# Four encoder layers in a software pipeline: the down products ahead of the turn of the second norm

## What was changed

In TensorE's slot the call that does the 16 down products of item k-3 stands ahead of the turn of the second norm of item k-2 instead of behind it. The fill and the tail of the pipeline, and the order on the other engines, stay as they are.

```diff
                 attend(t - 1, k - 1, (g - 1) % GROUPS)
                 project(t, k, g, layer_of(l, k, 0))
                 turn_attention(t - 1, k - 1, (g - 1) % GROUPS)
+                down(t - 3, k - 3, (g - 3) % GROUPS, layer_of(l, k, 3))
                 turn_norm2(t - 2, k - 2, (g - 2) % GROUPS)
-                down(t - 3, k - 3, (g - 3) % GROUPS, layer_of(l, k, 3))
                 output(t - 1, k - 1, (g - 1) % GROUPS, layer_of(l, k, 1))
                 up(t - 2, k - 2, (g - 2) % GROUPS, layer_of(l, k, 2))
```

## What the kernel has to compute

```python
h = layernorm(x, ln1_s, ln1_b)
q, k, v = h @ Wq + bq, h @ Wk + bk, h @ Wv + bv
attn = linear_attention(elu(q) + 1, elu(k) + 1, v)
x = x + (attn @ Wo + bo)                            # residual 1
h = layernorm(x, ln2_s, ln2_b)
x = x + relu(h @ W1 + b1) @ W2 + b2                 # up, down, residual 2
```

## The kernel as it stood

| | us |
|---|---|
| median of 3 runs | 679.33 (678.42 to 679.89) |
| profiled execution, its own time | 681.28 |
| its span | 679.5 |
| TensorE matmul busy | 576.6 (85%) |
| TensorE matmul busy from 500 to 520 us | 19.25 of 20, granted clock 1.00 |
| VectorE busy | 436.4 (64%) |
| ScalarE busy | 247.8 (36%) |
| GpSimd busy | 312.2 (46%) |

### Its profile

One profiled execution on the slowest core, in us unless ns is written; L12 is line 12 of the kernel. 1 busy time (PEld: TensorE's weight loads), 2 busy tenths in 40 slices (PEclk: granted clock), 3 DMA queues, 4 the chain that ended last, 5 costly groups with the idle time before them and its releaser, 6 DMA issues.

```text
span 679.5 us, 13005 instructions
## 1 busy us (share of the span) xinstructions
PE 576.6 (85%) x4715; PEld 472.8 (70%) x4715; DVE 436.4 (64%) x1330; ACT 247.8 (36%) x472; POOL 312.2 (46%) x313
## 2 busy tenths in 40 slices
PE   6988887579988888889899777899999999999881
PEld 5767654578977887788885666676667766677650
DVE  4589788953434333433434876778888788887793
ACT  3143254003223222322333134334444344445754
POOL 4766103876666666566552342323332223423431
PEclk9999897769999999989999979699999999999996
DMA  8980001227767776776717900000100000000001
GB/s 294 414 322 21 21 24 28 54 68 240 260 213 216 254 228 211 223 248 196 238 59 270 360 1 1 13 2 6 32 12 4 15 27 4 15 17 1 1 0 62
DMA packets 29568, 79.45 MB, mean 117 GB/s; under 512 B 7104, under 2 KB 12096, under 8 KB 29264
## 3 DMA queue, kind: packets, MB, share of 16 engines
q1 hardware_dynamic: 23088, 65.66, 27.2%
q0 software_dynamic: 6432, 13.16, 7.3%
HBM read 62.57 MB, written 16.25 MB: 116 GB/s over the span
## 4 chain that ended last, share of the span: by engine, by line
PE 58%; DVE 25%; issue 10%; ACT 3%; another core or an unknown queue 2%; POOL 1%; DMA 0%; DVEq 0%; ACTq 0%; SPq 0%; POOLq 0%
PE bank L814 12%; PE bank L1002 9%; PE bank L990 8%; PE bank L824 8%; DVE stats L267 3%; DVE arena L306 2%; PE bank L966 2%; PE bank L893 2%; PE bank L573 2%; DVE hidden L1864 2%; PE bank L808 2%; DVE mv L271 1%; ACT hidden L1249 1%; PE bank L918 1%
## 5 line engine op out<-in xcount | busy, mean ns | idle before, releaser
L282 POOL TENSOR_TENSOR rstd<-veps,minus_half 128x4 f32<-128x4 f32 x52 | 53.9, 1037 | 227.3 <-DVE veps L275 221.7
L814 PE MATMUL bank<-hidden,ring 128*128 128x160 f32 x768 | 118.6, 304 | 1.9 <-DVE hidden L1852 1.8
L814 PEld LDWEIGHTS bank<-hidden,ring 128*128 128x128 f32 x768 | 109.2, 194 | 2.7 <-DVE hidden L1852 2.2
L1864 DVE TENSOR_TENSOR hidden<-bank,hidden 128x480 f32<-128x480 f32 x64 | 41.9, 654 | 105.6 <-issue 57.8
L1482 POOL DMA_INDIRECT returned_rows<-x1t,scatter_all x80 | 79.7, 996 | 55.0 <-PE bank L814 25.0
L824 PE MATMUL bank<-hidden,ring 128*128 128x160 f32 x384 | 66.3, 309 | 26.0 <-DVE hidden L1864 18.2
L824 PEld LDWEIGHTS bank<-hidden,ring 128*128 128x128 f32 x384 | 55.6, 192 | 32.7 <-DVE hidden L1864 22.4
L1249 ACT ACTIVATE hidden<-bank 128x480 f32<-128x480 f32 x64 | 37.2, 581 | 96.9 <-remote 44.0
L1475 POOL DMA_INDIRECT arena<-dispatch_rows,gather_all x50 | 53.1, 1061 | 33.3 <-DVE scatter_all L1810 14.1
L1314 ACT ACTIVATE arena<-bank,layer_cols 128x512 f32<-128x512 f32 x64 | 43.8, 687 | 60.6 <-PE bank L990 60.6
L1002 PE MATMUL bank<-ring,arena 128*128 128x128 f32 x512 | 60.0, 275 | 1.4 <-issue 1.4
(11 more groups left out here) (234 smaller groups left out, 1076.1 us busy)
## 6 DMA issues: line engine op xcount, KB each, us to landing
ring<-in_ew SPq DMA_DIRECT2D x64, 576.0 KB
returned_rows<-zeros SPq DMA_DIRECT2D x16, 512.0 KB, 15.2
arena<-returned_rows SPq DMA_DIRECT2D x6, 512.0 KB, 13.7
hidden<-returned_rows SPq DMA_DIRECT2D x4, 512.0 KB
ring<-returned_rows SPq DMA_DIRECT2D x4, 512.0 KB
ring<-in_l1w SPq DMA_DIRECT2D x8, 256.0 KB, 2.6
returned_rows<-x1t,scatter_all POOLq DMA_INDIRECT x80
shared<-in_xr SPq DMA_DIRECT2D x1, 1024.0 KB, 8.1
```

What stands on the lines that cost most here:

```text
L282: pool.tensor_tensor(rstd[:, s, :], veps[:, s, :], minus_half[:], ALU.pow).then_inc(sem(f"rstd{which}_ready"), 1)
L814: mm = pe.matmul(bank[2 * (n % 2) + part][:, CAP * f:CAP * f + CAP], ring[:, n % RING, P * (FB * part + f):P * (FB * part + f) + P], E["xt ...
L1864: v.tensor_tensor(E["prod"][:, n % 2, :], bank[2 * (n % 2)][:, 0:FB * CAP], E["silu"][:, n % 2, :], ALU.mult).then_inc(sem("prod_g_ready"), 1)
```

## A guess before measuring

The prediction took TensorE to pace the layers at 14.2 us a slot, the loop growing to about 16.3 us through late residual 2. Twelve slots add 25.2 us, the last 0.3: 679.3 + 25.5 gives 704.8, predicted 705 us, between 699 and 711.

## Timing with the edit

Run time went up by 4.2%.

The changed kernel takes 708.72 us (median of 10 runs, 707.14 to 711.86), the kernel before 679.75 us beside it. The ratio is 1.0417, with a 95% interval of 1.0394 to 1.0441: 4.2% slower, some 29 us in the medians. The instructions are the same, and the profiled span grew by 27.5 us, from 679.5 to 707.0 us.

The account below looks back on a forecast made before the run.

Parts of the forecast that it names:

- That the line exists: ScalarE: second norm's columns, then exponential of the keys; VectorE: key features, then residual 2, so residual 2 starts 2.1 us late.
- no slack in front of the next slot's turn of the first norm: On TensorE, that turn started 0.05 us behind the apply, so the delay is not won back within a slot.
- The size of the delay: Residual 2 on VectorE starts at 517.1, 2.1 us late; twelve slots hand it on, 25.2 us; loop about 16.3 us.
- the short wait that the change removes: TensorE's wait for normalised rows ahead of the second norm's turn, about 0.3 us; down products end that much earlier.
- 25.2 + 0.3 us: Twelve slots hand on 2.1 us each, 25.2 us; the last, with no next first norm, some 0.3 us.
- The other side: Exponential not held up, or VectorE makes up 2.1 us: 13 x 0.3 = 4 us saved, about 675.5 us; faster 0.04.

## Afterwards

### Why the forecast of a slowdown was right, and where it was off

**The main cause.** The changed kernel took 708.72 us beside 679.75 us. The forecast had residual 2 held up by a line of instructions on two engines, and that is what the runs show. Residual 2 (the addition that closes a layer) of the oldest item in the slot stands on VectorE behind the key features, these wait for the exponential of the keys, and that stands on ScalarE behind the columns of the second norm. The change made TensorE turn the second norm 3.1 us later, counted from the start of the turn of the attention (4.01 us behind it, 519.29 to 523.30, in place of 0.89 us), and that made residual 2 later, though its own input, the down products, came earlier. These are the rows of before that this is counted from, the turn of the attention and the down products:
```profile
509.81 0.60 PE L893 MATMUL bank<-consts,arena 128*128 128x128 f32 x4
...
511.19 3.74 PE L1002 MATMUL bank<-ring,arena 128*128 128x128 f32 x32
```
On another chip, with ScalarE's two instructions (the columns of the second norm and the exponential) swapped and TensorE's new order kept, the kernel took 684.23 us beside 683.01 us for the kernel before. With residual 2 and the statistics put ahead of the key features on VectorE instead, it took 684.09 us. So either swap alone removes the slowdown of 4.2% (what is left of it, 0.1 or 0.2%, is within the noise), and that line is its cause. The reverse holds too: with TensorE's old order and only the exponential made later, the time rose to 751.03 us there.

**That the line exists** was read from the instructions of one slot before, and it was right. The Trainium skill says in "PSUM — Partial Sum Buffer", section "Engine vs sequencer instructions", that the queues of ScalarE, VectorE and GpSimd are strictly first in, first out. The trace of the changed kernel agrees: VectorE idled 2.94 us ahead of the key features, and for the last 2 us of that the down products, which residual 2 reads, had ended.

**That there is no slack in front of the next slot's turn of the first norm** was right. Before, it had started 0.05 us behind the end of the apply that it needs. After the change TensorE waits 1.54 us there.

**The size of the delay, forecast at 2.1 us in each of twelve slots, was too large.** The traces give 1.65 us at full clock: 15.88 us a slot, measured with extra matmuls in TensorE's new wait, which kept the clock up (see below), less 14.23 us before. That makes 19.8 us in place of 25.2. From the start of the turn of the attention to the start of residual 2 it took 5.15 us before (509.81 to 514.96) and 6.78 us after (519.29 to 526.07); the forecast had made 7.3 us of the latter. Most of the 0.5 us between these two lies on TensorE. The forecast let the down products end only 0.3 us earlier, by the short wait that the change removes, and so had the turn of the second norm end 5.0 us behind the start of the turn of the attention. But they also pass that turn itself: they start 0.44 us behind the start of the turn of the attention (519.29 to 519.73) in place of 1.38 us (509.81 to 511.19), so they end 0.94 us earlier, and the turn behind them has ended after 4.61 us (519.29 to 523.90). Adding the busy times of the three groups of matmuls (0.60 + 3.74 + 0.66 = 5.00 us) gives the same excess, as in the rows each group starts before the one ahead of it has ended. The other 0.1 us is of that kind too: residual 2 starts 0.61 us behind the start of the key features, not 0.68 us. To place an instruction, starts have to be subtracted, not durations added.

**The clock was missing from the sum.** The forecast took the matmuls of the loop at the speed of before. In the changed kernel, five of twelve slots have a stretch of low clock behind TensorE's new wait of 1.5 us, and each is 1.5 to 1.7 us longer for it. With 1.5 us of matmuls that nobody reads put in that wait the clock stayed at 1.00 in the whole loop, the slots lost 8.2 us in the profile, and the ratio to the kernel before was 1.0341 in place of 1.0417, though on another chip. The Trainium skill, "TensorE: Matmul & The Clock Gate", Part 1, has it that the default state is throttled and activity releases the throttle. The two profiles agree with it: the granted clock was 0.91 to 0.97 in six stretches of 20 us without the extra matmuls and 1.00 in all of them with them.

**The two errors nearly cancel.** Forecast: 25.2 + 0.3 us. Measured in the profiles: 19.8 us for the delay, 8.2 us for the clock, less 0.5 us outside of the twelve slots, 27.5 us in all. The delay was put too high by 5.4 us, and the 8.2 us of the clock were put at nothing. So 705 us stood against 708.72 us, and that nearness is partly luck.

**The other side**, a gain of some 4 us from the short wait saved in each slot, did not come even where the delay was taken out by one of the two swaps (684.23 and 684.09 us against 683.01 us). The wait of 0.29 us ahead of the turn was traded for 0.27 us ahead of the up products, which now wait for the columns of the second norm: the turn ends with only the output products between it and the up products.

### What to carry to other kernels

In a pipeline of engines that each work in order, moving an instruction back on one engine can delay all that stands in line behind its readers, on every engine that waits for them; follow it through each program order until it comes back to the engine that sets the pace, and compare with the slack there. The cure may be a swap on an engine that was never touched. Take times from starts in the rows, as busy times of groups of matmuls overlap. If the loop gains a wait on TensorE of even 1.5 us, add a term for the clock, and give the range room on that side.

### What the runs showed of the hardware that was not expected

The same wait of 1.54 us was followed by a granted clock of 1.00 in one slot and by stretches of 0.72 and 0.85 in the next, in one execution. Only five of twelve slots paid for it. What decides between them was not tried.

Matmuls that nobody reads, 1.5 us of them in each slot, kept the clock at 1.00 through the loop and took 8.2 us off it in the profile. The ratio to the kernel before was 1.0341 against 1.0417, on two chips, so how much the median gains is not firmly shown.

With a wait of 3.4 us in each slot, where the exponential alone was made later, the clock was down in every 20 us stretch from 440 to 660 us (0.83 to 0.91), and about 18 us of the 64.5 us that the loop grew by are beyond the delay itself.
